# Half of the source factors of a graph kernel looked up by matrix products instead of fetched by indirect DMA

**Profiler page.** The page is one execution under the profiler, slowest core; times in us unless marked ns, Lnnn a source line. Parts: engine busy times, 40 slices in busy tenths (PEclk is TensorE's granted clock), DMA queues, the critical chain, the costliest instruction groups (busy, mean ns, idle before and its releaser), DMA issues. The chain is left out here.

```text
span 1620.8 us, 23487 instructions
## 1 busy us (share of the span) xinstructions
PE 1008.6 (62%) x5753; PEld 600.2 (37%) x5753; DVE 1141.8 (70%) x3597; ACT 698.0 (43%) x1572; POOL 1209.5 (75%) x1188
## 2 busy tenths in 40 slices
PE   1992777777777775576666662004999999920000
PEld 0220344444444443466566662002555555510000
DVE  2998899999999996699999996002777777720000
ACT  1792666666666664033333333002666666610000
POOL 0787777777777777777777777777777777777775
PEclk9995899999999998778888896556999999965555
DMA  5102455555555652111111220012333333100000
GB/s 152 24 20 47 141 181 179 188 196 192 179 179 187 191 177 90 51 41 41 41 41 52 59 62 29 23 40 58 84 75 82 78 78 79 55 23 23 22 19 8
DMA packets 111479, 141.25 MB, mean 87 GB/s; under 512 B 60676, under 2 KB 71721, under 8 KB 111305
## 3 DMA queue, kind: packets, MB, share of 16 engines
q10 hardware_dynamic: 27527, 80.42, 14.5%
q0 software_dynamic: 37632, 29.82, 8.2%
q1 hardware_dynamic: 46230, 30.00, 7.3%
HBM read 77.90 MB, written 68.11 MB: 90 GB/s over the span
## 5 line engine op out<-in xcount | busy, mean ns | idle before, releaser
L1234 POOL DMA_INDIRECT x_all<-in_x_dram,idx x392 | 432.1, 1102 | 160.8 <-issue 119.2
L1254 POOL DMA_INDIRECT x1t<-x_all,idx x196 | 196.4, 1002 | 59.7 <-issue 59.1
L1279 POOL DMA_INDIRECT out_dram<-x_all,idx x196 | 195.7, 998 | 59.7 <-issue 58.8
L1244 POOL DMA_INDIRECT d_all<-dinv_t,idx x196 | 192.8, 984 | 59.8 <-issue 52.5
L1270 POOL DMA_INDIRECT x_all<-x1t,idx x196 | 190.2, 970 | 61.4 <-issue 53.2
L708 PE MATMUL ps<-xT,sq 128*128 128x196 bf16 x1568 | 185.5, 291 | 51.5 <-DVE xT L1105 47.0
L708 PEld LDWEIGHTS ps<-xT,sq 128*128 128x128 bf16 x1568 | 167.1, 115 | 64.4 <-issue 52.2
L666 PE MATMUL ps<-xT,wx_d 64*96 64x512 f32 x392 | 138.4, 641 | 38.4 <-ACT cT L508 38.4
L1146 DVE TENSOR_TENSOR_SCAN x_in<-x_in,ps 64x512 f32<-64x512 f32 x49 | 62.9, 1284 | 123.3 <-PE ps L753 120.7
L536 ACT ACTIVATE t_e<-vc_e 128x64 f32<-128x64 f32 x196 | 47.7, 244 | 235.4 <-DVE vc_e L1099 235.4
L508 ACT ACTIVATE cT<-ps,bc 96x512 f32<-96x512 f32 x196 | 123.0, 678 | 3.5 <-PE ps L666 3.4
(11 more groups left out here) (154 smaller groups left out, 2335.0 us busy)
## 6 DMA issues: line engine op xcount, KB each, us to landing
x_in<-in_x_dram ACTq DMA_DIRECT2D x48, 512.0 KB, 4.0
x1t<-x_in ACTq DMA_DIRECT2D x48, 512.0 KB, 4.7
out_dram<-outb ACTq DMA_DIRECT2D x48, 512.0 KB, 4.9
x_in<-next_t SPq DMA_DIRECT2D x49, 256.0 KB, 3.4
x_all<-in_x_dram,idx POOLq DMA_INDIRECT x392, 2.7
mask<-prev_t SPq DMA_DIRECT2D x49, 128.0 KB
cT<-look_t SPq DMA_DIRECT2D x49, 128.0 KB
d_all<-dinv_t,idx POOLq DMA_INDIRECT x196
```

The lines of the kernel that those rows point to most:

```text
L1234: pool.indirect_dma_start(x_e[:, c, t, h, :], None, x, at(c, h * TPC + t)).then_inc(g_x[c % 4], 16)
L1244: pool.indirect_dma_start(d_all[:, column:column + 1], None, dinv_t, at(c, t)).then_inc(g_d[c % 4], 16)
L1254: pool.indirect_dma_start(x1t, at(c, 2 * TPC + t), x_e[:, c, t, 1, :], None, bounds_check=N - 1, oob_is_err=False).then_inc(q_sc[c % 4], 16)
L1279: pool.indirect_dma_start(out, at(k, 3 * TPC + t), x_e[:, k, t, 0, :], None, bounds_check=N - 1, oob_is_err=False).then_inc(r_sc[n % 4], 16)
```

**Timings so far.**

| what | us |
|---|---|
| time, median of 3 runs | 1619.24 (1617.99 to 1620.47) |
| profiled execution: its own time / its span | 1622.44 / 1620.8 |
| POOL busy, whole span (x1188) | 1209.5 |
| DVE busy, whole span | 1141.8 |
| PE busy, whole span | 1008.6 |
| last store of the dense pass, queue busy | 645.67 to 649.32 |
| first product `w_x` of the sums loop starts | 652.92 |
| first fetch of the messages loop starts, end of POOL | 1106.62, 1620.8 |
| one selection L1105 on DVE, in the second half of the sums loop (35.8 us for 100) | 0.358 |
| ACT, 128x512 from PSUM (L496) / 128x1024 from PSUM (L519), mean | 0.595 / 1.114 |
| granted TensorE clock, mean over the sums loop (675 to 976 us) | 0.85 |

**Task.**

```python
# layer 0, degree-normalised sums
deg = ones(N).at[src].add(1.0)
dinv = rsqrt(deg)
y = segment_sum((dinv[src] * dinv[dst])[:, None] * x[src], dst, N) + (dinv * dinv)[:, None] * x
x = layernorm(x + y)
# layer 1, messages; gelu throughout
h = gelu(concat([x[src], x[dst], edge_attr], 1) @ W_m1 + b_m1)
boxes = segment_sum(gelu(h @ W_m2 + b_m2), dst, N)
c = gelu(concat([x, boxes], 1) @ W_c1 + b_c1)
x = layernorm(x + x + gelu(c @ W_c2 + b_c2))
```

**Modification.** Of the four tiles of a chunk, the source factors of two (`LS = 2`) are no longer fetched but looked up as the destination degrees are: each one-hot product has 6 tiles for 4, the two being those of the chunk 4 ahead (`AHEAD = 4`). The loop therefore has 4 more passes at its start. The same `rsqrt` steps that serve the destination make `dinv` of the looked-up degree, and a small copy puts it into `d_all`. The one-hots come no longer from DVE compares but from ACT, as `Sign(code + 0.5 - row)`; the table is made into one of halved differences (`steps`), by 16 small products ahead of the loop, so that the sum of signs gives the same value. The lookup has six PSUM banks in two sets for four; for that `ps_w` and `ps_ag` have one bank each and `fsum` three slots. On PE the lookup stands between the two kinds of transposes, on DVE `v_e` stands ahead of the prefix sum. Setup computes a second code row and column for the sources.

```diff
 RS = 8
 LQ = 4
 LC = CH * J // LQ
-LR = P * LQ
+LS = 2
+LW = (TPC + LS) * P
+AHEAD = 4
...
-def each_chunk(body, unroll, skew):
-    for n in range(CH + skew):
+def each_chunk(body, unroll, skew, first=0):
+    for n in range(first, CH + skew):
...
+        look_s = nc.dram_tensor("look_s", (EP,), F16).ap()
...
 
         parts = xT[:, 0, :].bitcast(BF16)[:, 0:LQ * 2 * LC].rearrange("p (g a b) -> p g a b", g=LQ, a=2)
-        l_hot = sq[:, :, :].rearrange("p a b -> p (a b)").bitcast(BF16).rearrange("p (s g e) -> p s g e", s=2, g=LQ)
-        l_row = cT[:, 0:EC].bitcast(F16).rearrange("p (s e) -> p s e", s=2)
-        l_sel = xT[:, 1, 0:TPC * LC].rearrange("p (t b) -> p t b", t=TPC)
+        steps = zT[:, 0, :].bitcast(F16)[:, 0:LQ * 2 * LC].rearrange("p (g a b) -> p g a b", g=LQ, a=2)
+        l_hot = [a[:, :, :].rearrange("p a b -> p (a b)").bitcast(F16)[:, 0:LQ * LW].rearrange("p (g e) -> p g e", g=LQ)
+                 for a in (sq, outb)]
+        l_row = cT[:, 0:LW].bitcast(F16).rearrange("p (s e) -> p s e", s=2)
+        l_sel = [a[:, 1, t * LC:(t + 1) * LC] for a, n in ((xT, TPC), (zT, LS)) for t in range(n)]
 
...
-        ps_w = [ps[0:D, s, :] for s in range(2)]
-        ps_ag = [ps[:, 3 + s, 0:EF] for s in range(2)]
-        look_bank = lambda s, t: (5, 6, 7, 2)[2 * s + t // 2]
-        ps_look = [[ps[:, look_bank(s, t), (t % 2) * LC:(t % 2 + 1) * LC] for t in range(TPC)] for s in range(2)]
+        ps_w = ps[0:D, 0, :]
+        ps_ag = ps[:, 3, 0:EF]
+        look_bank = lambda s, t: (5, 6, 4, 7, 2, 1)[3 * s + t // 2]
+        ps_look = [[ps[:, look_bank(s, t), (t % 2) * LC:(t % 2 + 1) * LC] for t in range(TPC + LS)] for s in range(2)]
+        ps_step = [ps[:, 4 + 2 * a:6 + 2 * a, 0:2 * LC].rearrange("p b (h c) -> p b h c", h=2) for a in range(2)]
...
+        def looked(c):
+
+            return slice(0 if c.real() else EC, LW if c.back(-AHEAD).real() else EC)
+
+        def rows_landed(c):
+
+            return 16 * sum((0 <= n < CH) + (0 <= n + AHEAD < CH) for n in range(-AHEAD + (c.n + AHEAD) % 2, c.n + 1, 2))
...
-            sp.dma_start(look_t.rearrange("(q e) -> q e", e=RE), rlook).then_inc(s_same, 16)
-            sp.wait_ge(s_same, 48)
+            sp.dma_start(look_t.rearrange("(q e) -> q e", e=RE), rlook[0]).then_inc(s_same, 16)
+            sp.wait_ge(s_ri, 17)
+            sp.dma_start(look_s.rearrange("(q e) -> q e", e=RE), rlook[1]).then_inc(s_same, 16)
+            sp.wait_ge(s_same, 64)
...
-            def mask_in(c):
-                if c.n >= 2:
-                    sp.wait_ge(q_f, c.n - 1)
-                sp.dma_start(mask[0:D, c.slot, :], prev_t[c.n * EC:(c.n + 1) * EC].partition_broadcast(D)
-                             ).then_inc(q_mk[c.slot], 16)
-                if c.n >= 2:
-                    sp.wait_ge(q_hot, c.n - 1)
-                sp.dma_start(l_row[:, c.slot, :], look_t[c.n * EC:(c.n + 1) * EC].partition_broadcast(P)
-                             ).then_inc(q_row[c.slot], 16)
-
-            each_chunk(mask_in, 2, 0)
+            def rows_in(c):
+                s = c.back(-AHEAD)
+                if c.n + AHEAD >= 2:
+                    sp.wait_ge(q_hot, c.n + AHEAD - 1)
+                if c.real():
+                    sp.dma_start(l_row[:, c.slot, 0:EC], look_t[c.n * EC:(c.n + 1) * EC].partition_broadcast(P)
+                                 ).then_inc(q_row[c.slot], 16)
+                if s.real():
+                    sp.dma_start(l_row[:, c.slot, EC:LW], look_s[s.n * EC:s.n * EC + LS * P].partition_broadcast(P)
+                                 ).then_inc(q_row[c.slot], 16)
+                if c.real():
+                    if c.n >= 2:
+                        sp.wait_ge(q_f, c.n - 1)
+                    sp.dma_start(mask[0:D, c.slot, :], prev_t[c.n * EC:(c.n + 1) * EC].partition_broadcast(D)
+                                 ).then_inc(q_mk[c.slot], 16)
+
+            each_chunk(rows_in, 2, 0, -AHEAD)
...
+                if c.n < CH:
+                    act.wait_ge(q_row[c.slot], rows_landed(c))
+                    if c.n + AHEAD >= 2:
+                        act.wait_ge(q_look, c.n + AHEAD - 1)
+                    else:
+                        for i in range(2):
+                            act.wait_ge(d_st[i], 16 * ((CH - 1 - i) // 2 + 1))
+                    for i in range(LQ):
+                        ins = act.activation(l_hot[c.slot][:, i, looked(c)], l_row[:, c.slot, looked(c)], ACT.Sign,
+                                             bias=step_r[:, i:i + 1])
+                    ins.then_inc(q_hot, 1)
...
-            each_chunk(sums_pass, 2, 5)
+            each_chunk(sums_pass, 2, 5, -AHEAD)
...
-            for a in (0, 1, 2, 3, 4, 5, 7):
+            for a in (0, 1, 2, 3, 4, 5, 7, 8):
                 if a == 7:
-                    pe.wait_ge(s_ri, 8)
+                    pe.wait_ge(s_ri, 14)
+                row = rscol if a == 8 else rows[:, a, :]
                 for h in range(2):
-                    mm = pe.transpose(ps_i[:, a // 2, a % 2, h, :], rows[:, a, h * P:(h + 1) * P],
-                                      ident[0:ROWS, 0:ROWS])
-                if a in (5, 7):
+                    mm = pe.transpose(ps_i[:, a // 2, a % 2, h, :], row[:, h * P:(h + 1) * P], ident[0:ROWS, 0:ROWS])
+                if a in (5, 8):
                     mm.then_inc(s_iT, 1)
...
+            pe.wait_ge(s_consts, 5)
+            for a in range(2):
+                for g in range(LQ):
+                    pe.matmul(ps_step[a][:, g // 2, g % 2, :], step_d[:, :], parts[:, g, a, :], start=True, stop=False)
+                    mm = pe.matmul(ps_step[a][:, g // 2, g % 2, :], (step_n if g else step_p)[:, :], parts[:, (g - 1) % LQ, a, :],
+                                   start=False, stop=True)
+            mm.then_inc(q_step, 1)
+            pe.wait_ge(q_step, 3)
+
+            def look(b, tiles):
+
+                for t in tiles:
+                    for g in range(LQ):
+                        for a in range(2):
+                            mm = pe.matmul(ps_look[b.slot][t], l_hot[b.slot][:, g, t * P:(t + 1) * P], steps[:, g, a, :],
+                                           start=g == 0 and a == 0, stop=g == LQ - 1 and a == 1)
+                return mm
 
...
                     pe.wait_ge(q_w, b.n + 1)
-                    if b.after(2):
-                        pe.wait_ge(q_f, b.n - 1)
+                    if b.n >= 1:
+                        pe.wait_ge(q_f, b.n)
                     for t in range(TPC):
-                        mm = pe.transpose(ps_w[b.slot][:, t * P:(t + 1) * P], w_x[:, b.slot, t, :], ident[:, :])
+                        mm = pe.transpose(ps_w[:, t * P:(t + 1) * P], w_x[:, b.slot, t, :], ident[:, :])
                     mm.then_inc(q_wT, 1)
+                if -AHEAD <= b.n < CH:
+                    pe.wait_ge(q_hot, b.n + AHEAD + 1)
+                    if b.n + AHEAD >= 2:
+                        pe.wait_ge(q_sel, b.n + AHEAD - 1)
+                    look(b, range(0 if b.real() else TPC, TPC + LS if b.back(-AHEAD).real() else TPC)).then_inc(q_look, 1)
                 if d.real():
                     pe.wait_ge(q_f, d.n + 1)
-                    if d.after(2):
-                        pe.wait_ge(q_v, 6 * (d.n - 1))
+                    if d.n >= 1:
+                        pe.wait_ge(q_v, 6 * (d.n - 1) + 5)
                     for t in range(TPC):
-                        mm = pe.transpose(ps_ag[d.slot][:, t * D:(t + 1) * D], fsum[:, d.slot, t * P:(t + 1) * P],
-                                          ident[0:D, 0:D])
+                        mm = pe.transpose(ps_ag[:, t * D:(t + 1) * D], fsum[:, d.n % 3, t * P:(t + 1) * P], ident[0:D, 0:D])
                     mm.then_inc(q_fT, 1)
-                if b.real():
-                    pe.wait_ge(q_hot, b.n + 1)
-                    if b.after(2):
-                        pe.wait_ge(q_sel, TPC * (b.n - 1))
-                    for t in range(TPC):
-                        for g in range(LQ):
-                            for a in range(2):
-                                mm = pe.matmul(ps_look[b.slot][t], l_hot[:, b.slot, g, t * P:(t + 1) * P], parts[:, g, a, :],
-                                               start=g == 0 and a == 0, stop=g == LQ - 1 and a == 1)
-                    mm.then_inc(q_look, 1)
-
-            each_chunk(sums_pass, 2, 3)
+
+            each_chunk(sums_pass, 2, 3, -AHEAD)
...
 
+            def place(node, column, look, base):
+
+                dve.tensor_scalar(rtm2, node, J // LQ - 1, None, ALU.bitwise_and).then_inc(s_ri, 1)
+                then(dve.tensor_scalar(rsrc, node, 11, 2, ALU.arith_shift_right, ALU.logical_shift_left), s_ri, base + 2)
+                then(dve.tensor_tensor(column, rsrc, rtm2, ALU.add), s_ri, base + 3)
+                dve.tensor_scalar(rtm2, node, 2, LQ - 1, ALU.arith_shift_right, ALU.bitwise_and).then_inc(s_ri, 1)
```

(175 more changed lines are left out.)

1 line of the change is left out of this document (removed).

**Predicted.** With 98 fetches (126 us) off POOL, the sums loop was to become the limit: 53 passes of 6.5 us from some 674 end the stores at 1025 for 1104.7, 79 us gained, giving 1540 us, range 1522 to 1572.

**Outcome.** Run time went down by 5.6%.

The changed kernel took 1529.02 us (median of 4 runs, 1526.76 to 1530.08) against 1619.06 us for the kernel before in the same comparison: a ratio of 0.9442, 95% interval 0.9425 to 0.9458. Its profiled execution took 1526.76 us and has a span of 1525.2 us, 95.6 less than before. The medians differ by 90.0 us only: the profiled execution of the kernel before was a longer one of its kind (1622.44 us), that of the changed kernel its shortest, so distances between the two profiles come out some 5 us larger than those between the times.

A forecast was written before the change was run, and what follows sets the result against it.

The forecast's parts named there:

- the gain would be cut short by the sums loop: Stores of the sums: 126 us less fetching on POOL is an upper bound; the loop becomes the limit, leaving 79 us.
- the end of the stores: After the sums loop: last result at 1019 us, stores of the sums end at 1025, for 1104.7 before.
- What follows the stores: Messages loop after the stores of the sums: keeps its length, being paced by POOL.
- the larger lookup would fit under the pass: Sums loop: the changed work of DVE, PE (some 5.5 us) and ACT (some 3.2 added to 2.0) fits under the pass.
- that sum: DVE work in a sums-loop pass, 6.45 us before: compares go, two selections of 0.36 and a copy come, net 0.3 less.
- the four compares that went: DVE in the sums loop: a pass loses the four compares, 1.14 us.
- the small copy: DVE in the sums loop: a pass gains a small copy, near 0.15 us.
- 48 products: PE lookup in the sums loop: grows from 32 products (2.89 us) to 48 (4.3 us), some 5.5 of the pass in all.
- The Sign passes: ACT in the sums loop: gains four Sign passes, some 3.2 us by their widths, beside its 2.0.
- 6.5 us for a pass: Sums loop: one pass takes 6.5 us, for 6.72 before, over 53 passes.
- The first product `w_x`: Start of the sums loop: table steps and four light passes move the first product from 652.9 to some 674 us.
- The slower side, TensorE at its slow form: PE lookup at 7.2 us for 48: PE-bound pass of 8.3, stores end near 1120, program 1635 us; chance of slower 0.06.

**Why the prediction came out right, with a pass taken too long.**

**The main cause.** GpSimd issues all indirect DMAs in order, and 98 fetches of 1.29 us no longer stand ahead of the stores of the sums, for which the messages loop waits. With all 196 fetches put back and everything else of the change kept, the kernel took 1619.85 us, the time of before (ratio 0.9995, 0.9986 to 1.0005), though its loop ran at the new pace. With nothing but the 98 fetches taken out of the kernel before, it took 1531.10 us, and the full change took 1529.02. The fetches account for the gain; the reworked loop is what makes leaving them out legitimate, and it earns nothing by itself.

**That the gain would be cut short by the sums loop: right.** The forecast said that the stores could not use all of the 126 us, since they also need the results of the sums loop. 126 us of GpSimd time were removed and 94.6 came off at the end of the stores (90 off the time). The stores began 123 us earlier (725.9 for 848.9), and then lost 28 us waiting: they lasted 284 us for 256. The other 98 fetches taken out as well changed the time to 1527.98 us, that is, by nothing measurable. What follows the stores kept its length, as forecast: 516.1 us to the end of the span for 517.1.

**That the larger lookup would fit under the pass: right.** The forecast was that six tiles for four would lengthen the work of no engine beyond what VectorE (DVE) has in a pass. DVE stayed the busiest engine (284.79 of 295 us). It worked 6.10 us a pass where it had worked 6.45, so it gained 0.35 us where 0.3 was forecast. Two terms of that sum were off and nearly cancelled, which is luck: the four compares that went had taken 1.29 us in the mean from 700 to 950 us (48.0 us for 149), not the 1.14 of the one early pass that was read, and the small copy took 0.28 us in the mean for a forecast 0.15. TensorE took 4.25 us for 48 products, forecast 4.3, and 5.2 in the whole pass, forecast 5.5. The Sign passes took 3.40 us of ScalarE, forecast 3.2; halfway between the widths on record, 0.595 us at 512 and 1.114 at 1024, four would have been 3.4. In the Trainium skill, "ScalarE: Activation LUTs", section "What ACT_TABLE_LOAD costs", every switch to a different table set costs about 2.66 us, of which about 1.28 us are the load and the rest a drain. Here that cost didn't arise in the loop: the trace of the changed kernel holds three table loads in all, of 1.28 us each, none of them in the loop, where Sign, Square and Copy alternate 49 times. On the load's length the trace agrees with the page. The drain doesn't show: at the third load ScalarE's activation before it ended at 162.82 us and the next one started at 164.13, 1.31 us apart for the whole switch, and there the measurement decides.

**The step that was mis-sized: 6.5 us for a pass.** It took 6.32. The forecast took the 6.15 us of DVE work that its sum left and added some idle time. DVE was busy for 97% of the 6.32, 6.10 us, close to the 6.15 that the sum gave; so the 0.35 us of idle time allowed on top was the part too large: there was 0.2. The first product `w_x` started at 668.6 and not 674, a figure that the forecast gave without working it out from rows, and the last passes are shorter than the middle ones. Together the last result came at 997.1 for a forecast 1019. Only 15 of these 22 us reached the end of the stores (1010.1 for 1025): the last six chunks' results each came 4.1 us after the one before (971.97 to 996.33), and GpSimd needs 5.2 us for a chunk's four stores, so it fell behind there and ended 13 us after the last result, not 6. The time came out 11 us under the forecast 1540 and inside the range; the rest of the 15 us is the distance of the two profiled executions from the medians.

**The slower side, TensorE at its slow form: it did not come.** The forecast's way to 1635 us was a lookup at the pace of one early pass of the kernel before, 4.79 us for 32 products. The granted clock rose to 0.99, 2.4 GHz nearly throughout, from 0.85 before. TensorE had more work and was idle for less of the time (busy for 82% of the loop, 68% before): from 700 to 950 us it waited once a pass, for 1.2 us in the mean ahead of the lookup, where it had waited twice, 0.9 us there and 1.1 us ahead of the transposes of `fsum`. With the compares on VectorE and the pass at 7.48 us it was busy for 76% of the stretch from 700 to 950 us, and the clock was 0.92; one of the lookups there took 5.88 us for 48 products. In the Trainium skill, "TensorE: Matmul & The Clock Gate", section "Wait — 56ns, not 53.3ns?", matmuls at 2.4 GHz start N / 2.4 GHz plus about 2.5 ns apart. For 196 columns that is an estimate of 84 ns by the page; in the changed kernel the weight loads of 48 products, one ahead of each, took 4.04 us, 84 ns each, which agrees.

**What carries the lookup.** Moving the one-hots to ScalarE is the part without which most of the gain would have been lost: with compares on VectorE the kernel took 1584.46 us, 55 us more, since VectorE, busy for 98% of the time there, paces the loop. Whether the order of the lookup among the transposes, the two sets of banks and the three slots of `fsum` matter wasn't tried; those are not shown to do anything for the time.

**What to carry to other kernels.**

When one engine issues several streams of DMAs in order, an early stream can cost the end of the program its full length even though nobody waits for its data; look for what stands behind it in the queue. Price such a removal twice, once by the issue time that goes and once by the moment at which the data of the next stream is ready, and take the later: here 126 us were removed and 90 gained, and taking out the other 98 fetches, another 126 us, brought nothing measurable. Work that replaces DMAs should go to an engine that doesn't pace the loop, even if it does it in more time: four Sign passes on ScalarE, 3.40 us together, cost nothing that could be measured, and four compares on VectorE, 1.41 us together, cost 55 us over the whole loop.

**What the runs showed of the hardware that was not expected.**

A short copy on VectorE and the first of the root steps behind it took longer in the changed kernel than the same instructions with the compares on VectorE, 280 against 158 ns and 256 against 162 ns in the mean over 700 to 950 us. Single copies take between 0.15 and 0.43 us. The first group is that of the changed kernel, the second that of the kernel with compares on VectorE (line, engine, operation, shapes and count, then busy us and mean ns):

```profile
L1119 DVE COPY d_all<-sm 128x2 f32<-128x2 f32 x39 | 10.9, 280 | 0.0
L842 DVE TENSOR_SCALAR sm<-sm 128x10 int32<-128x10 int32 x39 | 10.0, 256 | 0.0
```

```profile
L831 DVE TENSOR_SCALAR sm<-sm 128x10 int32<-128x10 int32 x33 | 5.3, 162 | 0.0
L1108 DVE COPY d_all<-sm 128x2 f32<-128x2 f32 x33 | 5.2, 158 | 0.0
```

The long ones go with the indirect DMA instructions of GpSimd (POOL). In these rows of the changed kernel's timeline (start us, us, what), the DMA instruction ends at 806.61 us (805.63 + 0.98), the copy at 806.60 and the root step at 806.62:

```profile
805.63 0.98 POOL L1329 DMA_INDIRECT x1t<-x_all,idx  x1 [0.30 <-issue]
...
806.18 0.42 DVE L1119 COPY d_all<-sm 128x2 f32<-128x2 f32 x1
806.25 0.37 DVE L842 TENSOR_SCALAR sm<-sm 128x10 int32<-128x10 int32 x1
```

From 700 to 950 us of the changed kernel, 20 of 39 copies took over 0.22 us; each of them had started 0.55 to 0.72 us into such an instruction and ended within 10 ns of its end, and none of the 19 others had started in that part of one. With all 196 fetches back it was 12 of 39 copies, with no fetches at all, when GpSimd issued only stores, 25 of 39 (269 ns in the mean), and each again ended within 10 ns of a DMA instruction's end. With the compares on VectorE all 33 copies started in the first 0.4 us of such an instruction or after its end, and none was long. So a copy that starts late in an indirect DMA instruction of GpSimd, fetch or store, ends only with it; what holds it stays open. In the rows above this is worth some 0.3 us of a pass.

Four compares on VectorE grew little with their width: 1.29 us in the mean at 512 elements (single passes from 700 to 950 us 1.13 to 1.41), and 1.41 in the mean at 768.
